# A new order of the setup in a float32 gated cross-attention kernel: low weight parts, tables, first scores and bias product

**Trace summary.** The page is one execution under the profiler, slowest core; times in us unless marked ns, Lnnn a source line. Parts: engine busy times, 40 slices in busy tenths (PEclk is TensorE's granted clock), DMA queues, the critical chain, the costliest instruction groups (busy, mean ns, idle before and its releaser), DMA issues. The chain is left out here.

```text
span 2010.8 us, 40479 instructions
## 1 busy us (share of the span) xinstructions
PE 1920.7 (96%) x12469; PEld 1494.6 (74%) x12470; DVE 1110.7 (55%) x1765; ACT 784.5 (39%) x1557; POOL 1225.4 (61%) x1383
## 2 busy tenths in 40 slices
PE   6799999999999999999999999999879999999799
PEld 5587877878787787878778787786658766666587
DVE  4556565656556566565656656565447533333287
ACT  3244454444545444454444445454432122222000
POOL 2377677776867777677777767675522533332463
PEclk9899999999999999999999999999889999999899
DMA  6754848466483755738375483746135454444787
GB/s 220 199 142 126 228 108 221 120 172 179 127 240 97 197 149 144 209 114 234 104 188 153 134 242 97 214 126 198 50 129 199 144 170 146 146 146 131 199 246 212
DMA packets 171275, 331.82 MB, mean 165 GB/s; under 512 B 20295, under 2 KB 69447, under 8 KB 170583
## 3 DMA queue, kind: packets, MB, share of 16 engines
q1 hardware_dynamic: 154316, 285.79, 49.9%
q0 software_dynamic: 10800, 33.30, 6.1%
q10 hardware_dynamic: 6112, 12.13, 1.8%
HBM read 214.83 MB, written 115.80 MB: 164 GB/s over the span
## 5 line engine op out<-in xcount | busy, mean ns | idle before, releaser
L940 DVE TENSOR_REDUCE neg_max<-score 112x1 f32<-112x750 f32 x512 | 480.7, 939 | 553.6 <-PE score L1246 552.1
L646 ACT ACTIVATE probs_t<-st 125x448 f32<-125x448 f32 x768 | 413.8, 541 | 501.9 <-PE st L1272 499.0
L515 POOL TENSOR_TENSOR acc<-acc,probs_t 125x448 f32<-125x448 f32 x256 | 310.4, 1212 | 53.9 <-ACT probs_t L646 52.7
L1272 PE MATMUL st<-q_stack,k_stack 98*125 98x224 f32 x1536 | 330.4, 297 | 3.1 <-DMA q_stack<-shift_rows 1.8
L1210 PE MATMUL proj<-ctx_hi,weights 128*128 128x376 f32 (+1 forms) x1024 | 329.2, 347 | 0.0
L517 POOL TENSOR_TENSOR acc<-acc,probs_t 125x448 f32<-125x448 f32 x256 | 295.0, 1152 | 20.1
L1272 PEld LDWEIGHTS st<-q_stack,k_stack 98*125 98x125 f32 x1536 | 266.4, 189 | 54.7 <-issue 24.9
L1246 PE MATMUL score<-k_stack,q_stack 96*112 96x512 f32 (+1 forms) x1024 | 283.5, 358 | 16.9 <-DMA k_stack<-k_parts 8.7
L1220 PE MATMUL proj<-weights,ctx_hi 128*125 128x512 f32 x768 | 248.8, 405 | 5.0 <-issue 5.0
L507 POOL TENSOR_TENSOR acc<-probs_t 125x448 f32<-125x448 f32 x128 | 145.7, 1140 | 163.8 <-PE pv L1323 145.5
L1246 PEld LDWEIGHTS score<-k_stack,q_stack 96*112 96x112 f32 x1024 | 160.1, 178 | 70.3 <-issue 46.7
(11 more groups left out here) (238 smaller groups left out, 2759.5 us busy)
## 6 DMA issues: line engine op xcount, KB each, us to landing
k_stack<-k_parts SPq DMA_DIRECT2D x192, 375.0 KB, 6.3
ctx_raw<-in_ctx_t SPq DMA_DIRECT2D x64, 375.0 KB, 9.9
k_parts<-k_hi SPq DMA_DIRECT2D x64, 375.0 KB, 6.8
k_parts<-k_lo SPq DMA_DIRECT2D x64, 375.0 KB, 7.4
y_slots<-y_sb SPq DMA_DIRECT2D x71, 256.0 KB, 3.0
q_stack<-q_parts SPq DMA_DIRECT2D x64, 224.0 KB, 6.0
gu_sb<-in_w_gu ACTq DMA_DIRECT2D x4, 2048.0 KB, 15.1
x_in<-in_x SPq DMA_DIRECT2D x16, 448.0 KB, 9.2
```

The source lines that it names most:

```text
L515: nc.gpsimd.tensor_tensor(both, both, tiles(c, p, pair, 0), ALU.add).then_inc(half_added, 1)
L646: act.activation(probs_t[0:KW, (c * PHASES + p) % 2, u % HC, :], st[u % 2][0:KW, 0:2 * L], ACT.Exp)\
L940: nc.vector.tensor_reduce(neg_max[:, h // HC % 2, h % HC, t:t + 1], score[0:QW, 0:S], axis=AX.X, op=ALU.max, negate=True).then_inc(maxed, 1)
L1272: ins = nc.tensor.matmul(st[u % 2][0:KW, k * L:(k + 1) * L], k_stack[0:SHIFTED, h, kt * KW:(kt + 1) * KW], q_stack[0:SHIFTED, h, :], start ...
```

**Timings so far.**

- median of three runs: 2016.85 us (2014.12 to 2017.68)
- the profiled execution: 2012.53 us, span 2010.8 us
- granted TensorE clock, mean over the span: 0.981
- TensorE matmul (PE) busy: 1920.7 us, 96% of the span
- GpSimd (POOL) / VectorE (DVE) / ScalarE (ACT) busy: 61% / 55% / 39%
- DMA: 331.82 MB, mean 165 GB/s
- first transposed score (start of batch 0): 78.41 us from the span's start

**Task.**

```python
def _L0_xattn_ref(q_x, k_x, v_x, energy_coeffs, Wq, bq, Wk, bk, Wv, bv, Wo, bo):
    Q = (q_x @ Wq + bq).reshape(Bq, Lq, H, Dh).transpose(0, 2, 1, 3)
    K = (k_x @ Wk + bk).reshape(Bq, -1, H, Dh).transpose(0, 2, 1, 3)
    V = (v_x @ Wv + bv).reshape(Bq, -1, H, Dh).transpose(0, 2, 1, 3)
    scores = jnp.einsum('bhqd,bhkd->bhqk', Q, K) / jnp.sqrt(jnp.float32(Dh))
    energy = jnp.abs(energy_coeffs).mean(axis=-1)
    energy = energy / (energy.max(axis=-1, keepdims=True) + 1e-08)
    gate = (energy > THRESHOLD).astype(scores.dtype) * 0.9 + 0.1
    scores = scores * gate[:, None, None, :]
    attn = jax.nn.softmax(scores, axis=-1)
    out = jnp.einsum('bhqk,bhkd->bhqd', attn, V)
    return out.transpose(0, 2, 1, 3).reshape(Bq, Lq, Dm) @ Wo + bo

x = x + jnp.tanh(g_xattn[0]) * _L0_xattn_ref(_layernorm(x), ctx_1024, ctx_1024, ctxb_2048x32, ...)
x = x + jnp.tanh(g_ffn[0]) * _L0_ffn_ref(_layernorm(x), ...)    # routed and shared experts
```

**Patch.** VectorE makes the low parts of V's weights before the chain of small operations that makes the gate, not behind it. The loads of the bias tables, the router's weights and `wo` go out behind the load of the second stack, not ahead of the store of the first K chunk. For the first four heads of element 0 the two query halves use different PSUM tiles (`score`, and the pair of `st` banks, now allocated as one tile), so that a score waits for the maximum before last. The projection of value tile 2 goes ahead of the first scores, and that of value tile 3 is spread otherwise. The product of V's bias with `wo`, with the VectorE operations that use it, goes behind the last score of the setup, and the wait for its result moves to the first product of probabilities and V.

```diff
--- before.py
+++ after.py
@@ -40,7 +40,7 @@
 BODY = ("V4", "V5", "O0", "SH1", "O1", "XT0", "XT1", "K0a", "Q0", "K0b", "SH2", "Q1", "K1a",
         "K1b", "K2a", "K2b", "K3a", "SH3", "K3b", "YT0", "YT1", "LG", "V0", "V1", "SH0", "V2", "V3")
 OF_LAST = ("O0", "O1", "YT0", "YT1", "LG")
-SETUP = ("XT0", "XT1", "Q0", "Q1", "V0", "V1", "K0a", "K0b", "K1a", "K1b", "K2a", "K2b", "K3a", "K3b", "V2", "SH0", "V3")
+SETUP = ("XT0", "XT1", "Q0", "Q1", "V0", "V1", "K0a", "K0b", "K1a", "K1b", "K2a", "K2b", "V2", "K3a", "K3b", "SH0", "V3")
 FIRST = tuple(i for i in BODY if i not in OF_LAST)
 LAST = ("V4", "V5", "O0", "SH1", "O1", "G0", "SH2", "U0", "G1", "U1", "SH3", "G2", "YT0", "YT1", "LG", "U2", "G3", "U3")
 KEYS = ("K0a", "K0b", "K1a", "K1b", "K2a", "K2b", "K3a", "K3b")
@@ -160,10 +160,11 @@
         zeros = sb("zeros", [P, QT])
 
         score = ps("score", [P, 1024])
-        st = [ps(f"st{i}", [P, 512]) for i in range(2)]
+        st_pair = ps("st_pair", [P, 1024])
+        st = [st_pair[:, i * 512:(i + 1) * 512] for i in range(2)]
         proj = [ps(f"proj{i}", [P, 512]) for i in range(BANKS)]
         pv = ps("pv", [P, 512])
-        down_bank = (st[0][:, :], st[1][:, :], score[:, 0:512], score[:, 512:1024])
+        down_bank = (st[0], st[1], score[:, 0:512], score[:, 512:1024])
 
         wk_in = sem("wk_in")
         wv_in = sem("wv_in")
@@ -262,6 +263,10 @@
         def pieces(b, h, t):
             return b * PIECES + h * QT + t
 
+        def score_place(b, h, t):
+
+            return st_pair if isinstance(b, int) and b == 0 and h < HC and t == 1 else score
+
         def query_parts(n, i):
 
             if isinstance(n, int) and n == 0 and i == 1:
@@ -374,14 +379,15 @@
             sp.wait_ge(gate_loaded, 16)
             for i in range(1, 4):
                 sp.dma_start(ones_rows[:, i * ONES_H:(i + 1) * ONES_H, :], ones_rows[:, 0:ONES_H, :]).then_inc(ones_in, 16)
-            sp.dma_start(bv_col[:, :], bv).then_inc(tabs_in, 16)
-            sp.dma_start(g_col[:, :], g_xattn.rearrange("(a n) -> a n", a=1).broadcast_to([P, 1])).then_inc(tabs_in, 16)
-            sp.dma_start(bo_t[:, :], bo.rearrange("(a n) -> a n", a=1).broadcast_to([P, D])).then_inc(tabs_in, 16)
-            sp.dma_start(rw_sb[:, :, :], router_w.rearrange("(c p) e -> p c e", p=P)).then_inc(tabs_in, 16)
-            sp.dma_start(wo_sb[:, :, :], wo.rearrange("(c p) n -> p c n", p=P)).then_inc(tabs_in, 16)
             for c in range(DC - 1):
                 store_k(0, c)
                 load_stack(0, c)
+                if c == 1:
+                    sp.dma_start(bv_col[:, :], bv).then_inc(tabs_in, 16)
+                    sp.dma_start(g_col[:, :], g_xattn.rearrange("(a n) -> a n", a=1).broadcast_to([P, 1])).then_inc(tabs_in, 16)
+                    sp.dma_start(bo_t[:, :], bo.rearrange("(a n) -> a n", a=1).broadcast_to([P, D])).then_inc(tabs_in, 16)
+                    sp.dma_start(rw_sb[:, :, :], router_w.rearrange("(c p) e -> p c e", p=P)).then_inc(tabs_in, 16)
+                    sp.dma_start(wo_sb[:, :, :], wo.rearrange("(c p) n -> p c n", p=P)).then_inc(tabs_in, 16)
             store_k(0, 3)
 
             def batch(b, first, last):
@@ -715,16 +721,16 @@
             act.dma_start(gate_b[:, :], gate_dram[0:1, :].broadcast_to([P, S])).then_inc(gate_loaded, 16)
             for kt in range(2):
                 copy_values(0, kt, -1)
-            for name in KEYS[:4]:
+            for name in KEYS[:6]:
                 key_high(0, name, -1)
-            act.wait_ge(tabs_in, TABS)
-            act.activation(tanh_g[:, :], g_col[:, :], ACT.Tanh).then_inc(tanh_ready, 1)
-            for name in KEYS[4:]:
+            copy_values(0, 2, -1)
+            for name in KEYS[6:]:
                 key_high(0, name, -1)
             shift_high(0, 0, -1)
             place_shift(0, 0, -1)
-            for kt in (2, 3):
-                copy_values(0, kt, -1)
+            act.wait_ge(tabs_in, TABS)
+            act.activation(tanh_g[:, :], g_col[:, :], ACT.Tanh).then_inc(tanh_ready, 1)
+            copy_values(0, 3, -1)
 
             def batch(b, first, last):
                 n = b + 1
@@ -937,7 +943,7 @@
 
             def maximum(b, h, t):
                 dve.wait_ge(scored, pieces(b, h, t) + 1)
-                nc.vector.tensor_reduce(neg_max[:, h // HC % 2, h % HC, t:t + 1], score[0:QW, 0:S], axis=AX.X, op=ALU.max,
+                nc.vector.tensor_reduce(neg_max[:, h // HC % 2, h % HC, t:t + 1], score_place(b, h, t)[0:QW, 0:S], axis=AX.X, op=ALU.max,
                                         negate=True).then_inc(maxed, 1)
 
             def next_maximum(b, h, t):
@@ -975,6 +981,10 @@
             query_low(0, 0, -1)
             for d in (2, 3):
                 ctx_remainder(0, d)
+            for d in range(DC):
+                dve.wait_ge(wv_hi_done, d + 1)
+                nc.vector.tensor_tensor(wv_lo[:, d, :], wv_tmp[:, d, :], wv_hi[:, d, :].bitcast(F32), ALU.subtract)\
+                    .then_inc(wv_lo_done, 1)
             dve.wait_ge(energy_in, 16)
             link(nc.vector.tensor_reduce(e_max[0:B, :], gate_b[0:B, :], axis=AX.X, op=ALU.max))
             link(nc.vector.tensor_scalar(e_max[0:B, :], e_max[0:B, :], 1.0 / NF, 1e-8, ALU.mult, ALU.add))
@@ -983,10 +993,6 @@
             link(nc.vector.tensor_scalar(gate_b[0:B, :], gate_b[0:B, :], THRESHOLD, 1.0 - GATE_LOW, ALU.is_gt, ALU.mult))
             nc.vector.tensor_scalar(gate_b[0:B, :], gate_b[0:B, :], GATE_LOW, SCORE_SCALE, ALU.add, ALU.mult)\
                 .then_inc(gate_ready, 1)
-            for d in range(DC):
-                dve.wait_ge(wv_hi_done, d + 1)
-                nc.vector.tensor_tensor(wv_lo[:, d, :], wv_tmp[:, d, :], wv_hi[:, d, :].bitcast(F32), ALU.subtract)\
-                    .then_inc(wv_lo_done, 1)
             query_low(0, 1, -1)
             for d in range(DC):
                 dve.wait_ge(wk_hi_done, d + 1)
@@ -996,11 +1002,6 @@
                 gate_keys(0, name, -1)
             gate_keys(0, "K2a", -1)
             gate_keys(0, "K2b", -1)
-            dve.wait_ge(tabs_in, TABS)
-            dve.wait_ge(bvwo_done, 1)
-            dve.wait_ge(tanh_ready, 1)
-            link(nc.vector.tensor_tensor(bo_t[:, :], pv[:, :], bo_t[:, :], ALU.add))
-            nc.vector.tensor_scalar(bo_t[:, :], bo_t[:, :], tanh_g[:, :], None, ALU.mult).then_inc(bo_ready, 1)
             maximum(0, 0, 0)
             maximum(0, 0, 1)
             gate_keys(0, "K3a", -1)
@@ -1014,6 +1015,11 @@
             for h in (HC, HC + 1):
                 for t in range(QT):
                     maximum(0, h, t)
+            dve.wait_ge(tabs_in, TABS)
+            dve.wait_ge(bvwo_done, 1)
+            dve.wait_ge(tanh_ready, 1)
+            link(nc.vector.tensor_tensor(bo_t[:, :], pv[:, :], bo_t[:, :], ALU.add))
+            nc.vector.tensor_scalar(bo_t[:, :], bo_t[:, :], tanh_g[:, :], None, ALU.mult).then_inc(bo_ready, 1)
             setup_links = links[0]
             first_links = [0]
 
@@ -1239,11 +1245,14 @@
 
                 if h % HC == 0 and t == 0:
                     pe.wait_ge(stacked[h // HC], STACK_SET * (b + 1))
-                if not (isinstance(b, int) and pieces(b, h, t) == 0):
+                if not (isinstance(b, int) and b == 0 and h < HC):
                     pe.wait_ge(maxed, pieces(b, h, t))
+                elif h > 0:
+                    pe.wait_ge(maxed, pieces(b, h, t) - 1)
+                place = score_place(b, h, t)
                 at = 0
                 for w in HALF_N:
-                    ins = nc.tensor.matmul(score[0:QW, at:at + w], q_stack[0:ROWS, h, t * QW:(t + 1) * QW],
+                    ins = nc.tensor.matmul(place[0:QW, at:at + w], q_stack[0:ROWS, h, t * QW:(t + 1) * QW],
                                            k_stack[0:ROWS, h, at:at + w], start=True, stop=True)
                     at += w
                 ins.then_inc(scored, 1)
@@ -1276,7 +1285,9 @@
             def attend(b, c, p):
 
                 fixed = isinstance(b, int)
-                if p == 0 and not (fixed and b * DC + c == 0):
+                if p == 0 and fixed and b * DC + c == 0:
+                    pe.wait_ge(bo_ready, 1)
+                elif p == 0:
                     pe.wait_ge(normed, b * DC + c)
                 pe.wait_ge(exped, ticks(b, c, p * HC + HC))
                 for k in range(2):
@@ -1339,38 +1350,33 @@
                 project_k(0, "K0a", -1, (d, d + 1))
             for name in ("K0b", "K1a", "K1b", "K2a", "K2b"):
                 project_k(0, name, -1, (0, 4))
+            project_v(2, -1, (0, 4))
+            pe.wait_ge(ones_in, 16 * 3)
+            score_rows(0, 0, 0)
+            score_rows(0, 0, 1)
+            project_k(0, "K3a", -1, (0, 2))
+            score_rows(0, 1, 0)
+            project_k(0, "K3a", -1, (2, 4))
+            score_rows(0, 1, 1)
+            project_k(0, "K3b", -1, (0, 2))
+            score_rows(0, 2, 0)
+            project_k(0, "K3b", -1, (2, 4))
+            score_rows(0, 2, 1)
```

(37 more changed lines are left out.)

**Forecast.** TensorE is nearly always busy in the steady part, so only batch 0's start, bound by a setup chain, can move: 2.9 + 1.5 + 2.0 - 0.9 - 0.8 = 4.7 us, giving 2012.1 us, range 2008.0 to 2016.3.

**Effect.** Change in run time: -0.21%.

| | before | after |
|---|---|---|
| median of 20 runs each | 2015.93 us | 2012.97 us |
| ratio of the runs | | 0.9979, 95% interval 0.9971 to 0.9988 |
| profiled execution, span | 2010.8 us | 2014.3 us |
| first transposed score (batch 0 starts) | 78.41 us | 74.28 us |
| first four heads of batch 0 summed | 105.35 us | 101.27 us |

By the ratio the change takes 0.21%, about 4.2 us (2.4 to 5.8 by the interval); the two medians differ by less, 2.96 us, which lies inside that interval. The spans of the two profiled executions point the other way: single executions of the changed kernel lie between 2007.29 and 2018.3 us, so the span of one says nothing about 4 us. Stages can be compared, if one knows their jitter: in the five profiled kernels whose instructions are the same up to the first product with V's weights, that product starts at 23.66, 23.68, 23.93, 24.74 and 24.87 us.

What follows compares the result with a forecast made beforehand.

Steps and rivals of the forecast that it cites:

- The low weights: Setup, V's low weights ahead of the gate's chain: first K chunk expected to be stored 2.9 us earlier.
- The tables' loads: Setup, first K chunk's store: wo's load no longer runs beside it; 1.5 us estimated for the lost contention.
- Two places for the scores: Setup, first score to transposition of the maxima: scores and maxima overlap, 14.3 us becomes 12.3, gaining 2.0 us.
- The bias product: End of setup: 3.59 us product behind the last score, 1.81 us idle; 0.9 charged, as the shift's DMA ends the wait.
- The loads of element 1: Batch 0: element 1's context loads go out no earlier, so batch 0 meets them sooner; 0.8 us given back.
- The way to slower that the prediction named: wo lands late, product begins near 77, batch 0 near 81, context loads stall it two more: 2021.5 us; slower 0.07.

**Why the prediction was right in the sum, and where its terms were off.**

**The outcome and its main cause.** The kernel became 0.21% faster (ratio 0.9979, 0.9971 to 0.9988), by the ratio 4.2 us where 4.7 were forecast. The time was won in the setup, the stretch ahead of batch 0 (the attention of the first batch element): batch 0 starts at 74.28 us instead of 78.41, and its first four heads end at 101.27 instead of 105.35, 4.08 us earlier. What carries it is the pair of moves that takes the table loads out of the way of the first K chunk and puts the product of V's bias with `wo` at the end of the setup. With only this pair undone the gain is gone (ratio 1.0005, 0.9991 to 1.0018; four heads end at 104.65); with only this pair done it is there (0.9981, 0.9972 to 0.999; 103.14). The two moves belong together, since the product waits for `wo`, and neither was run without the other; the traces put a gain on the loads and a cost on the product. The other two parts of the change show in the setup's traces: undoing them made the four heads end 1.10 us (low parts of V's weights) and 1.94 us (two places for the scores) later. Their ratios, 0.9989 and 0.9991, lie between, but the intervals of about 0.1% either way do not separate them from the whole change.

**The low weights, forecast 2.9 us.** The prediction let the first K chunk be stored this much earlier once VectorE makes the low parts of V's weights ahead of the gate's chain. The mechanism was right and the size off: it was 2.18 us at that store. V's products did start 3.20 us earlier. But the gate became ready 2.2 us later, and its broadcast did not land about when the first K half was done, as the prediction held: it took 5.6 us instead of 3.6. DMA issues between 20 and 37 us (last column: us to landing), before and then after:
```profile
gate_b<-gate ACTq DMA_DIRECT2D x1, 375.0 KB, 3.6
```
```profile
gate_b<-gate ACTq DMA_DIRECT2D x1, 375.0 KB, 5.6
```
It was issued at 30.15 us, after the stores of the query parts had begun at 29.15, and no longer ahead of them. VectorE stood 3.86 us for it before the first K half. From V's first product to the store it took 15.36 us instead of 14.34; this is where the rest of the 3.20 us went. With the low weights alone put behind the gate again, the first score was 2.18 us later.

**The tables' loads, forecast 1.5 us.** The prediction moved them, `wo` above all, away from the first K chunk's store; no row stood behind the 1.5. Right in kind, too small: from the store to the load that waits for it 4.43 us instead of 6.55, which is 2.12. The cost is not a constant. With the loads put back beside the now earlier store it was 9.47 us, 5.0 more, as `wo` went out just 0.56 us ahead of the store instead of 2.82. The Trainium skill, "DMA: Bandwidth & Descriptors", section "Queues, rings and completion order", says that each of the 16 engines consumes the descriptors of an issuing engine's ring in order, though a later one may finish its write first. The traces here agree with that order: the load that waits for the store went out 4.43, 6.55 and 9.47 us after it, the longer, the more of `wo` lay ahead; that the transfers merely share the engines would fit as well, and no run tells the two apart.

**Two places for the scores, forecast 2.0 us.** The prediction let scores and row maxima of the first four heads overlap. Confirmed: 12.23 us from the first score to the transposition of the maxima instead of 14.33, and 15.55 with one place put back.

**The bias product, charged 0.9 us.** This step failed. The prediction held that the DMA of the shift rows (made from the row maxima; batch 0's first score needs them) would end the wait ahead of batch 0 and hide most of the product. By its own rows, 3.59 us of product in 1.81 us of idle time, 1.78 would have been left; no row halves that. The rows had their last packet by 68 us, more than 6 us before batch 0; they were issued at 64.09, ahead of the context loads of element 1 (from 70.19), and no longer behind them. What ended the setup was TensorE's own list: four scores, the last value tile and the product, much of it at 1.2 GHz, since the granted clock was 0.51 from 64.7 to 71.6 us. From the transposition to batch 0 it took 11.06 us instead of 8.71, a cost of 2.35. Two runs show both halves of this: with three quarters of the product left out, batch 0 started 3.56 us earlier relative to the first V product; and with a value tile's products put into TensorE's gaps ahead of the stretch, the same list ran at full clock and took 8.58 us, no longer than the stretch without the product before. So by these traces the lower clock makes up the whole of the 2.35 in the changed kernel. With the pair of moves alone, at full clock but with part of another value tile in the list too, the stretch took 9.78 us, 1.07 more than before and near the charge.

**The loads of element 1, charged 0.8 us.** The wait is there: VectorE stood 1.40 us for element 1's x and TensorE 1.25 us behind it. In the balance it was made up for by something that the prediction had not counted. Batch 0 opened at full clock (1.00 in its first six microseconds) where the kernel before had opened at 0.72, with TensorE having stood idle for 2.8 of the 8.7 us ahead of it. From its start to the end of the four heads batch 0 took 26.99 us, before 26.94. These loads are also the next limit: with three quarters of the product left out, the wait for x grew to 3.62 us, and of the 3.56 us only 1.64 were left at the end of the four heads.

**The way to slower that the prediction named** did not come about. It had `wo` land so late that the product begins near 77 us; `wo` had landed by 66.10, when ScalarE's tanh, which waits for it, ran, and the product began at 70.92 right behind the last score.

**So the sum.** 2.18 + 2.12 + 2.10 - 2.35 is 4.05 us, to 4.13 measured at batch 0's start. That this comes near the forecast 4.7 is in part luck: the low weights fell 0.7 short and the product cost 1.45 more than charged, while the loads gave 0.6 more and the 0.8 charged for element 1 was made up for. At batch 0's start the parts do not add up: the pair alone starts it 0.19 us earlier, the two others alone 1.83 later, all together 4.13 earlier. An earlier K store meets the table loads if these stay, as the 9.47 us show. At the end of the four heads the pair alone gives 2.21 us, the two others alone 0.70, all together 4.08; there the 1.17 us between sum and whole are about the jitter of the traces, and the ratios leave open whether the parts add up in time.

**What stays open.** How much the low weights and the two places add in time is not settled; at the end of the four heads the traces say 1.10 and, by the point from which one counts, 0.7 to 1.9 us, single executions with a jitter of about one. The new place of value tile 2 was not run alone against the kernel before. That the lead is kept to the end is shown by the ratio and not by the two traces: there it falls from 4.08 us to 1.18 at the end of the last batch element's attention, and the part behind, which the change leaves as it was, took 548.8 us instead of 544.2. The other traces say that this is the spread of single executions: between the same two marks the lead over the kernel before grew from 2.98 to 4.11 us with the gate's chain put first, and from 2.21 to 4.52 with the pair alone; over all seven it changed by -2.90 to +2.31 us, by +0.25 on the mean, and the part behind took 542.2 to 548.8 us. What makes the clock fall at one gap and not at another is left open, too.

**What to carry to other kernels.**

Before charging a piece of moved work against "the wait that is there", look up when the awaited thing will have landed after the move: the wait here was gone, as the DMA behind it was now issued 6 us ahead of the loads that it had followed before. What is issued just ahead of a critical transfer can cost most (here 9.47 us from store to load with 1 MB issued 0.56 us ahead, 6.55 with 2.82), so making that transfer earlier can raise the cost unless what lies ahead of it is moved too. For a gain of a few microseconds in 2000, compare stage marks in the trace with their start-up jitter, and take the verdict from the runs.

**What was not expected of the hardware.**

The low clock moved about instead of going away: filling TensorE's gaps lifted the granted clock from 0.69 to 1.00 in the stretch behind the transposition (changed kernel 63.2 to 74.3 us, with filler 64.95 to 73.5), but behind the wait 10 us into batch 0 it was down to 0.50 (84.3 to 90.3 us). And the landing of two small DMAs (the shift rows, 3.5 KB each, on ScalarE's queue) went with what SyncE's queue had to move: issued from 64.09 us they had their last packet before 68, issued from 70.57 beside 1.5 MB of context loads they had it between 77 and 78. All eight traces agree: where the context loads went out 4.7 us or more behind them, the last packet came within 4 us of their first issue (four traces); where these loads went out at most 2.9 us behind them, or ahead, it came after 6 to 8 us (the other four). No run changed that order alone.
